# Weight-group magnitude sums by 32-column matmuls, a three-part bf16 split and a spreading matmul

## The edit

From block 4 on, each of the four chunks of a block is multiplied with a 128 x 32 matrix of ones (`blk32`) into its own quarter of the partitions of one bank, so that row 32 i + j of the bank holds the sums of partition group j in chunk i. VectorE reduces the 4 column groups, splits the result (float32) into three bf16 parts, and three 128-column matmuls with a 128 x 128 matrix (`spread`) add the four quarters and the three parts and put each sum on the 4 partitions of its group. VectorE then makes the scales straight from PSUM. The first four blocks keep the old way. The spreading of block k and the first sums of block k + 1 are issued at set places between the matmuls of an earlier block.

```diff
+            blk32=np.kron(np.eye(32, dtype=np.float32), np.ones((4, 1), dtype=np.float32)).astype(BF),
+            spread=np.tile(np.kron(np.eye(32, dtype=np.float32), np.ones((1, 4), dtype=np.float32)), (4, 1)).astype(BF),
...
+    def slice_sum(k):
+
+        e.wait_ge(s["wabs"], k + 1)
+        if k == 4:
+            e.wait_ge(s["s2small"], 2)
+            e.wait_ge(s["sumc"], 32)
+        else:
+            e.wait_ge(s["wpart"], k)
+        for i in range(4):
+            m = e.matmul(P.p4[32 * i:32 * i + 32, :], b["blk32_sb"][:], b[f"aw{k % 4}"][:, i * 512:(i + 1) * 512],
+                         start=True, stop=True)
+        m.then_inc(s["wsl"], 1)
+
+    def spread_sum(k):
+
+        e.wait_ge(s["wsplit"], 4 * (k - 4) + 4)
+        if k == 4:
+            e.wait_ge(s["s2small"], 2)
+        if k >= 6:
+            e.wait_ge(s["wsc"], 2 * (k - 2) + 1)
+        for c in range(3):
+            m = e.matmul(P.p5[:, k % 2 * 128:k % 2 * 128 + 128], b["spread_sb"][:], b[f"wsp{k % 2}"][:, c * 128:(c + 1) * 128],
+                         start=(c == 0), stop=(c == 2))
+        m.then_inc(s["wtot"], 1)
...
-            if c == (12 if blk < 4 else 4) and tc == 1 and blk >= 1:
-                block_sum(blk + 3)
+            if tc == 1:
+                if c == 7 and blk >= 2:
+                    spread_sum(blk + 2)
+                if c == 11 and blk >= 1:
+                    slice_sum(blk + 3)
...
-            if c == 10 and k + 3 < NBLK:
-                block_sum(k + 3)
+            if c == 11 and k + 2 < NBLK:
+                spread_sum(k + 2)
+            if c == 13 and k + 3 < NBLK:
+                slice_sum(k + 3)
...
     def group_scales(k):
 
         e.wait_ge(s["wtot"], k + 1)
-        e.reduce_sum(b[f"wpart{k % 2}"][:].unsqueeze(2), sum_bank(P, k).rearrange("p (c j) -> p j c", c=4), axis=AX.X
-                     ).then_inc(s["wpart"], 1)
-        e.wait_ge(s["wpart"], k + 1)
-        e.tensor_scalar(b[f"wsc{k % 4}"][:], b[f"wpart{k % 2}"][:], 1.0 / 64, SCALE_MIN, ALU.mult, ALU.max
+        if k < 4:
+            total = b[f"wpart{k % 2}"][:]
+            e.reduce_sum(total.unsqueeze(2), sum_bank(P, k).rearrange("p (c j) -> p j c", c=4), axis=AX.X
+                         ).then_inc(s["wpart"], 1)
+            e.wait_ge(s["wpart"], k + 1)
+        else:
+            total = P.p5[:, k % 2 * 128:k % 2 * 128 + 128]
+        e.tensor_scalar(b[f"wsc{k % 4}"][:], total, 1.0 / 64, SCALE_MIN, ALU.mult, ALU.max
                         ).then_inc(s["wsc"], 1)
...
+    def split_sums(k):
+
+        n = 4 * (k - 4)
+        part, res, sp = b[f"wpart{k % 2}"], b["wres"], b[f"wsp{k % 2}"]
+        e.wait_ge(s["wsl"], k - 3)
+        if n:
+            e.wait_ge(s["wsplit"], n)
+        e.reduce_sum(part[:].unsqueeze(2), P.p4[:].rearrange("p (c j) -> p j c", c=4), axis=AX.X
+                     ).then_inc(s["wpart"], 1)
+        e.wait_ge(s["wpart"], k + 1)
+        if k >= 6:
+            e.wait_ge(s["wtot"], k - 1)
+        e.tensor_scalar(sp[:, 0:128], part[:], 1.0, None, ALU.mult).then_inc(s["wsplit"], 1)
+        e.wait_ge(s["wsplit"], n + 1)
+        e.tensor_tensor(res[:], part[:], sp[:, 0:128], ALU.subtract).then_inc(s["wsplit"], 1)
+        e.wait_ge(s["wsplit"], n + 2)
+        e.tensor_scalar(sp[:, 128:256], res[:], 1.0, None, ALU.mult).then_inc(s["wsplit"], 1)
+        e.wait_ge(s["wsplit"], n + 3)
+        e.tensor_tensor(sp[:, 256:384], res[:], sp[:, 128:256], ALU.subtract).then_inc(s["wsplit"], 1)
...
     for k in range(4, NBLK + 4):
+        if k == 4:
+            split_sums(4)
         if k < NBLK:
             group_scales(k)
             ternary(k)
+        if k + 1 < NBLK:
+            split_sums(k + 1)
```

More of the change, by code:

```diff
@@ L221 @@
         "wo0 wo1 wo2 wo3 wo4 wo5 xin0 xin1 xin2 xin3 womm wores x1copy x1sq x1stat s2small s2rs ln2 x1store "
-        "raw0 raw1 raw2 raw3 wpart wtot wsc wabs wsgn wmask wmul wq grp gate up sq sqmm "
+        "raw0 raw1 raw2 raw3 sumc wsl wsplit wpart wtot wsc wabs wsgn wmask wmul wq grp gate up sq sqmm "
         "r2small r2ln r2rs x1ld0 x1ld1 oscale oadd out0 out1").split()
@@ L244, in build @@
         ("ident", [128, 128], BF16, EI), ("ones_sq", [128, 128], BF16, EI), ("blk4", [128, 128], BF16, EI),
+        ("blk32", [128, 32], BF16, EI), ("spread", [128, 128], BF16, EI),
         ("abias", [128, H * 8], F32, EI), ("dist", [128, 512], F32, EI), ("causal", [128, 512], BF16, EI),
@@ L337, in build @@
     o = at(o, "hn", [128, NH2 * OWN], BF16)
+    for i in (0, 1):
+        o = at(o, f"wsp{i}", [128, 384], BF16)
+    o = at(o, "wres", [128, 128], F32)
+    o = at(o, "blk32_sb", [128, 32], BF16)
+    o = at(o, "spread_sb", [128, 128], BF16)
     o = at(9 * KB, "rbc", [128, OWN], F32)
@@ L1073, in sp_program @@
                     ).then_inc(s["x1store"], 16)
+    e.wait_ge(s["ln2"], 4 * DC)
+    for n_ in ("blk32", "spread"):
+        e.dma_start(out=b[n_ + "_sb"][:], in_=ap[n_]).then_inc(s["sumc"], 16)
     e.wait_ge(s["x1store"], 32 * DC)
```

## The computation

```python
def ternary_quant(w_fp32, g=64):
    w = w_fp32.astype(jnp.bfloat16)
    w_g = w.reshape(-1, g)
    scale = jnp.clip(jnp.mean(jnp.abs(w_g), axis=-1, keepdims=True), 1e-08, None)
    q = jnp.clip(jnp.round(w_g / scale), -1, 1)
    w_hat = (q * scale).reshape(w.shape)
    ...
wq_gu = ternary_quant(w_gate_up)            # [16384, 2048]
gate, up = jnp.split(jnp.einsum('bsd,hd->bsh', x, wq_gu), 2, axis=-1)
hn = rms_norm(silu(gate) * up)
wq_p = ternary_quant(w_proj)                # [2048, 8192]
return jnp.einsum('bsh,dh->bsd', hn, wq_p)
```

## Where the time went without the edit

| | before |
|---|---|
| time, median of 3 executions | 3074.02 us (3069.87 to 3468.95) |
| the profiled execution's own time | 3064.25 us |
| its span on the slowest core | 3062.7 us |
| TensorE matmul busy, whole span | 2601.1 us (85%) |
| VectorE busy, whole span | 1943.9 us (63%) |
| ScalarE busy, whole span | 1692.4 us (55%) |
| 1560 to 2560 us (gate and up): TensorE / VectorE / ScalarE busy | 1000.0 / 678.1 / 607.9 us |
| 2560 to 3050 us (projection): TensorE / VectorE / ScalarE busy | 490.0 / 336.2 / 237.6 us |

### One profiled run, no edit

How to read it: one execution, slowest core, us unless ns; L and a number is a source line. 1 busy time by engine, 2 the same in 40 slices (tenths; PEclk the granted TensorE clock), 3 DMA queues, 4 the chain that set the end, 5 groups by cost and what they waited for, 6 DMA issues and landing times.

```text
span 3062.7 us, 36837 instructions; the slowest of 8 cores (3045.6 to 3062.7 us)
## 1 busy us (share of the span) xinstructions
PE 2601.1 (85%) x11392; PEld 1131.7 (37%) x11392; DVE 1943.9 (63%) x2762; ACT 1692.4 (55%) x1964; POOL 162.9 (5%) x324
## 2 busy tenths in 40 slices
PE   3876789767676566667989999999999999999999
PEld 2323334323232122223434444444444444444444
DVE  5466789875664444433576666666666666676775
ACT  1123565677877666654255655656566565444442
POOL 1000000000000000000000000000000000000000
PEclk8888899988887777778999999999999999999999
DMA  9342114110001000019724333333333334545552
GB/s 222 74 76 76 61 57 90 63 56 8 1 1 28 1 1 0 1 41 219 166 42 69 63 68 67 65 69 63 69 66 66 69 63 86 108 93 109 96 110 56
DMA packets 58462, 209.51 MB, mean 68 GB/s; under 512 B 6816, under 2 KB 7072, under 8 KB 54048
## 3 DMA queue, kind: packets, MB, share of 16 engines
q0 software_dynamic: 36720, 135.28, 26.3%
q1 hardware_dynamic: 21552, 71.88, 6.9%
HBM read 325.62 MB, written 16.78 MB: 112 GB/s over the span
## 4 chain that ended last, share of the span: by engine, by line
PE 74%; DVE 12%; issue 6%; DMA 5%; ACT 3%; DVEq 1%; POOL 0%; ACTq 0%; POOLq 0%; SPq 0%
PE pq L567 28%; PE pq L593 14%; PE pf4t L485 5%; PE pf5t L488 5%; PE pq L469 4%; DVE u L815 4%; PE pf4t L513 3%; PE pf5t L513 3%; PE pq L535 2%; DVE dsb L825 2%; DMA wob<-wo 2%; DMA xt<-x_all 2%; DVE bst L765 2%; PE pf6t L456 2%; PE pf7t L456 1%
## 5 line engine op out<-in xcount | busy, mean ns | idle before, releaser
L567 PE MATMUL pq<-ln2x,aw 128*128 128x512 bf16 x4096 | 921.9, 380 | 11.7 <-DVE ln2x L883 11.7
L815 DVE SCALAR_TENSOR_TENSOR u<-dist_sb,pq 128x512 f32<-128x512 f32 x576 | 375.8, 677 | 362.0 <-PE pq L469 331.5
L648 ACT ACTIVATE u<-u,abias_sb 128x512 f32<-128x512 f32 x576 | 410.7, 713 | 349.0 <-DVE u L815 349.0
L567 PEld LDWEIGHTS pq<-ln2x,aw 128*128 128x128 bf16 x4096 | 400.7, 98 | 501.7 <-issue 21.2
L671 ACT ACTIVATE aw<-raw 128x2048 bf16<-128x2048 bf16 x192 | 366.1, 1907 | 379.1 <-PE pq L593 227.5
L485 PE MATMUL pf4t<-pr,vtm 128*128 128x512 bf16 x576 | 207.1, 497 | 301.9 <-ACT pr L640 207.2
L593 PE MATMUL pq<-hn,aw 128*128 128x512 bf16 x2048 | 452.5, 379 | 0.0
L673 ACT ACTIVATE raw<-raw 128x2048 bf16<-128x2048 bf16 x192 | 366.8, 1910 | 18.4 <-ACT aw L671 1.1
L640 ACT ACTIVATE pr<-u 128x512 bf16<-128x512 f32 x576 | 353.9, 615 | 0.0
L593 PEld LDWEIGHTS pq<-hn,aw 128*128 128x128 bf16 x2048 | 200.1, 98 | 241.9
L754 DVE TENSOR_TENSOR aw<-aw,raw 128x2048 bf16<-128x2048 bf16 x192 | 235.3, 1226 | 34.2 <-DVE aw L750 34.2
(11 more groups left out here) (104 smaller groups left out, 2127.2 us busy)
## 6 DMA issues: line engine op xcount, KB each, us to landing
raw<-wt POOLq DMA_DIRECT2D x192, 512.0 KB, 5.1
xt<-x_all SPq DMA_DIRECT2D x32, 1024.0 KB, 5.0
wqh<-wq POOLq DMA_DIRECT2D x32, 512.0 KB, 6.2
wob<-wo POOLq DMA_DIRECT2D x26, 512.0 KB, 17.0
x<-x_ofm SPq DMA_DIRECT2D x4, 2048.0 KB, 41.2
x1s<-x SPq DMA_DIRECT2D x32, 256.0 KB, 10.5
x1l<-x1s SPq DMA_DIRECT2D x16, 512.0 KB, 6.0
out_fm<-obuf SPq DMA_DIRECT2D x32, 256.0 KB, 5.2
```

Of the source, the lines that this page charges most:

```text
L567: m = e.matmul(pf(P, g % 4), chunk(P, blk, c), own(P, "ln2x", c, tc), start=(c == 0), stop=(c == DC - 1))
L648: e.activation(out=b[f"u{h}"][:], in_=b[f"u{h}"][:], func=AF.Tanh, scale=CS, bias=b["abias_sb"][:, c:c + 1]).then_inc(s["tanh"], 1)
L815: e.scalar_tensor_tensor(b[f"u{h}"][:].rearrange("p (k q) -> p k q", q=128), b["dist_sb"][:].rearrange("p (k q) -> p k q", q=128), SLOPES[ ...
```

## Forecast, written ahead of the run

From about 1560 us TensorE was taken to set the time; 64 us saved there over 188 sums, cut by VectorE's ring to 25 + 18 = 43 us, gave 3030 us, range 2993 to 3085.

## On the chip

Run time went up by 17.7%.

| | before | after |
|---|---|---|
| time, median (4 executions each) | 3072.12 us (3069.87 to 3468.95) | 3620.35 us (3605.09 to 3774.89) |
| ratio to before, 95% interval | | 1.1771 [1.1718, 1.1824]: slower |
| span on the slowest core | 3062.7 us | 3623.0 us |
| mean granted clock of that core | 0.918 | 0.850 |
| gate and up stage: first to last start of its matmuls | 1039.6 us | 1530.0 us |

What follows compares the result with a forecast made beforehand.

Steps and rivals of the forecast that it cites:

- the gating as load: Gate and up stage, VectorE: gating adds 1.28 us every second block, within 14.8 us of VectorE work for two blocks.
- the only wait that it asked about: TensorE, which keeps its order, waits at the spreading matmuls if VectorE's split is late; no size given.
- the ring: Split, spread, scale, ternary, next split, through VectorE and TensorE: the two engines about level, cutting the gain to 43 us.
- The gain on TensorE: Each block's sum: 0.22 us narrow matmuls plus about 0.3 us spreading replace 0.86 us; 0.34 us less, 64 us over 188.
- the trip through TensorE: Part of the ring outside VectorE: about 0.5 us, making the two engines level.
- 25 us gained: Gate and up stage: 0.2 us gained for each of 127 sums.
- The four new instructions: VectorE's splitting: four instructions of about 0.23 us and gaps of about 0.1 us, 1.3 us for each block.
- 18 us gained: Projection, where gating is absent: 0.3 us gained for each of 61 sums.
- The way to end slower that was named: Four narrow matmuls run one after another: 0.86 us stays, spreading adds 56 us, about 3130 us; slower by over 2%: 0.12.

## Afterwards

### Why the prediction was wrong

**The cause.** The kernel took 3620 us in place of the predicted 3030 because TensorE waits at every second block of the gate and up stage for VectorE's gating, the product of gate and up that empties a PSUM bank which TensorE needs next: 61 waits of 5.65 us, 345 us, and after each TensorE runs its next matmuls partly at its lower clock, some 2.6 us lost for 24 matmuls. The stage took 1530.0 us in place of 1039.6. The gating stands in VectorE's program behind the scales and ternary weights of a block three further on. Splitting the sum into two steps on TensorE with VectorE between them put the second step a block later, so VectorE waited for it with the gating still undone. This is shown from both sides: with the gating moved ahead of that wait and nothing else changed, the kernel took 3102.8 us, 1.1% more than before the change, and the stage 1028.9 us; and the kernel before, with only its wide sums moved a block later, took 3500.3 us, with 61 waits of the same kind, 4.6 us each, and without any part of the new sums.

**The step that failed.** The prediction counted the gating as load: "every second block adds 1.28 us of gating", summed with VectorE's other work into 14.8 us for two blocks, where it gave TensorE 15.3, and the only wait that it asked about was TensorE's at the spreading. That wait came to 3.7 us in the gate and up stage, and the one on the gating, which has no term in its sum, to 345 us. It followed the ring of the new instructions and not the lead of the old ones. It did not ask when the sum of a block now reaches VectorE, nor what else stands behind that wait in VectorE's order and which engine needs it. Both could be read from the diff and the trace before: the first gating's end was 4.3 us ahead of the group of matmuls that needed its bank, the sum that VectorE waits for moved later by a block and three matmuls, some 8.4 us, and VectorE's chain up to the gating grew by about 1.4 us (1.3 by the prediction's own count), which makes a lack of 5.5 us. The prediction gave slower by over 2% a chance of 0.12, and the one way there that it named was another.

**The gain on TensorE: right in kind, less in size.** The prediction put 0.52 us in place of 0.86 us for a block's sum, 0.34 us gained. Measured were 0.60 us, 0.26 us gained (7.51 us for a block in place of 7.77), so 49 us over 188 blocks and not 64. The narrow matmuls cost 0.33 us and 0.10 us more that goes with them, where 0.22 us were put down; the spreading cost 0.17 us, where three weight loads of 98 ns, 0.3 us, were put down. The two errors offset each other in part. With the gating ahead and only one bf16 part kept, so that hardly anything waits and the scales are coarser, a gain came out: 3010.5 us, 45 us less in gate and up and 14 us less in the projection than before.

**The ring: near in gate and up, wrong in the projection.** The ring is the order split, spread, scale, ternary weights, next split, which passes through both engines; the prediction had both take about 15.3 us for two blocks (14.8 us of VectorE and 0.5 us for the trip through TensorE, a figure for which it named no row) and counted 25 us gained. With the gating ahead, two blocks took 15.67 us, VectorE full, and before they took 15.97; the stage gained 11 us. The four new instructions and the trip (0.69 us, not 0.5) were a little underpriced. In the projection the prediction had 18 us gained, "where gating is absent"; there were 44 us lost. It left out the scaling of the output, four VectorE instructions of 0.69 us about every fourth block, which the ring has no room for: the spreading then waits 2.0 us, and the next 28 matmuls take 7.39 us in place of 6.05, some of them at the lower clock. With one part in place of three that wait is gone and the projection takes 482 us, against 495 before. Whether putting the output's scaling elsewhere would do the same with the full split was not tried.

**The way to end slower that was named** was that the narrow matmuls run one after another, for 3130 us. They do not: four took 0.33 us, where four wide ones take 0.86. The Trainium skill states this for its tiles ("TensorE: Matmul & The Clock Gate", Measured speedup vs the span model: three 32-column matmuls of 512 columns gain 2.38 times); the rows agree in kind, 0.86 / 0.33 = 2.6 times for four, and 2.0 times with the 0.10 us that goes with them. The way that it did end slower was not among those considered.

**The clock** was not in the prediction, because the stage ran at 1.00 before. About 160 of the 490 us lost in gate and up are matmuls at the lower level (61 x 2.6 us; their weight loads come 0.43 us apart in place of 0.216), so here a wait on a full TensorE cost about half as much again as its length.

### What to carry to other kernels

When a change splits one step of an engine into two with another engine between, look at the lead and not only at the busy time: write down when the result now reaches the consumer, and go through everything that stands behind that wait in the consumer's program and who needs it. Work whose inputs are long ready, and that another engine needs, belongs ahead of a wait and not behind it. A busy time that sums to less than a block says nothing of that, and here moving three lines was worth 501 us of the stage.

### What the runs showed of the hardware

Four 128 x 32 matmuls of 512 columns into four partition quarters of one bank took 0.33 us of TensorE's time and made the matmuls beside them 0.10 us longer; one wide one takes 0.216 us and four take 0.86. So they ran side by side, and some 0.21 us (0.33 + 0.10 - 0.216, an estimate) went with the turn into the narrow shape and back. In the kernel after, the first weight load of the four sits behind 0.42 us without a load, and the first load after them behind 0.23 us:

```profile
2510.95 0.10 PEld L534 LDWEIGHTS pf4t<-aw,blk_sb 128*32 128x32 bf16 x4 [0.42 <-issue]
2511.28 0.55 PEld L600 LDWEIGHTS pq<-ln2x,aw 128*128 128x128 bf16 x4 [0.23 <-issue]
```

The Trainium skill says that a change of tiling mode drains the array ("TensorEngine Tiling (Array Packing)", Key Properties); these gaps agree with that, and no run here takes it apart.

Waits of nearly the same length do not cost the same clock: after waits of 4.45 us (one bf16 part in place of three), 24 matmuls took from 6.4 to 8.1 us from case to case, after waits of 4.58 us (the old sums a block later) from 6.5 to 8.1, after waits of 5.6 us (the change) 7.6 to 7.9, and 5.18 at full clock. And the lower level can come some time after the wait: where the spreading in the projection waited 2.01 us (the change with the gating ahead), the next matmuls still ran at full clock, 0.98 us for the four behind the spreading (0.96 otherwise), and only behind them the longer times began, 0.55 us for the narrow four (0.33 otherwise) and 7.39 us for the next 28.
